# A transformer block: copying the first heads within SBUF and refilling the wait ahead of attention

### What does this kernel compute?

```python
mod = (_silu(L0_c) @ L0_wmod).reshape(L0_c.shape[0], 6, 1, -1)
sa, ca, ga, sb, cb, gb = (mod[:, i] for i in range(6))
ga = (2 * (ga >= 0) - 1) * jnp.maximum(jnp.abs(ga), 0.25)
h = _layernorm(x, axis=-1) * (1 + ca) + sa
# attention: q, k, v = h @ W.T; rotary on q and k; softmax(q k / 8, causal) v; @ Wo.T
x = x + ga * attention(h)
h = _layernorm(x, axis=-1) * (1 + cb) + sb
x = x + gb * ffn(h)
```

### Which lines change?

The keys' head 0 and the queries' heads 0 and 1 no longer go through the spill: ten (and for head 1 four more) small SBUF to SBUF copies, issued by SyncE's queue, bring them to `kT_h`, `kT_l` and `qT`. The rotated halves of items 0 and 1 are split as soon as each is there. The two steps of the key tiles go in another order, each waiting only for its half of the input. Tiles 8 and 9 (a fourth query tile pair) and six modulation products are worked ahead of the periods; the last two products follow in period -3. Batch 1's rows are transposed and modulated in periods 11 and 13, the gates in 19 and 23 instead of 2 and 4, and the gates' small operations go from VectorE to GpSimd. Matmuls on a zero tile (`warm`) stand ahead of the first products. ScalarE's queue issues fewer loads.

```diff
-SPLIT_AT = [None] * 5 + [-2, -1, 1, 3, 5, 7, 8, 9, 11, 13, 14, 18, 20, 24, 28] + [30 + 2 * i + 2 * (i > 3) for i in range(FFN_CHUNKS)]
+SPLIT_AT = [None] * 6 + [-1, 1, 3, 5, 7, 8, 9, 11, 13, 14, 18, 20, 24, 28] + [30 + 2 * i + 2 * (i > 3) for i in range(FFN_CHUNKS)]
...
-BEFORE = 16
+BEFORE = 20
 
 
 def steps_before(n):
 
-    return BEFORE + 2 * (n - FIRST_PERIOD) if n <= 0 else min(BEFORE + 6 + n + n // 2, 2 * len(TILES))
+    return max(BEFORE, min(22 + 2 * n if n < 0 else 22 + n + n // 2, 2 * len(TILES)))
...
+XN2_AT, GATES_AT = (11, 13), (19, 23)
...
-        xn2 = over(ph, [P, T, D])
+        xn2 = chunk_space(w_l, FFN_CHUNK, [P, T, D])
...
+        def by_head(eng, dst, it, part, c, head):
+
+            return eng.dma_start(dst, rot16[head:P:4, it, part, c, :])
+
+        def query_half(eng, part, c, head):
+            at = part * HD + c * HW
+            by_head(eng, qT[at:at + HW, head, :], 1, part, c, head).then_inc(q_first[head], 16)
...
                 rows = spill[it].rearrange("(r j) s -> r j s", j=4)
                 if kind == "q":
                     wait(sp, s_done, 12 * (n - 1))
-                    sp.dma_start(qT[:, q_slot(n, 0):q_slot(n, 0) + G, :], rows).then_inc(q_landed[n % 2], 16)
+                    first = 2 if it == 1 else 0
+                    at = q_slot(n, 0)
+                    sp.dma_start(qT[:, at + first:at + G, :], rows[:, first:]).then_inc(q_landed[n % 2], 16)
                 else:
                     wait(sp, s_done, 48 * (n - 1))
+                    first = 1 if it == 0 else 0
                     for at in (0, HD):
-                        sp.dma_start(kT_h[at:at + HD, n % 2, :, :], rows[0:HD]).then_inc(k_landed[n % 2], 16)
-                    sp.dma_start(kT_l[0:HD, n % 2, :, :], rows[HD:P]).then_inc(k_landed[n % 2], 16)
+                        sp.dma_start(kT_h[at:at + HD, n % 2, first:, :], rows[0:HD, first:]).then_inc(k_landed[n % 2], 16)
+                    sp.dma_start(kT_l[0:HD, n % 2, first:, :], rows[HD:P, first:]).then_inc(k_landed[n % 2], 16)
...
             sp.dma_start(xs[:, 0:T, :], xv[:, 0:T, :]).then_inc(ld_x, 16)
-            for i in range(2):
-                load_chunk(i)
+            load_chunk(0)
+            sp.dma_start(xs[:, T:2 * T, :], xv[:, T:2 * T, :]).then_inc(ld_x1, 16)
+            load_chunk(1)
             sp.dma_start(cos_sb[:, :], cos).then_inc(ld_rope, 16)
             sp.dma_start(sin_sb[:, :], sin).then_inc(ld_rope, 16)
-            for i in range(2, 5):
-                load_chunk(i)
+            load_chunk(2)
+            load_chunk(3)
+            for i in range(1, 3):
+                sp.dma_start(wm[:, i], wmod[:, :, 512 * i:512 * (i + 1)]).then_inc(ld_mod2, 16)
+            load_chunk(4)
+            load_chunk(5)
             sp.dma_start(gate_sb[:, :, :], gateT).then_inc(ld_ffn, 16)
+            for c in range(2):
+                sp.wait_ge(high_first, c + 1)
+                for at in (0, HD):
+                    by_head(sp, kT_h[at + c * HW:at + (c + 1) * HW, 0, 0, :], 0, 0, c, 0).then_inc(k_first, 16)
+            for c in range(2):
+                sp.wait_ge(low_first, c + 1)
+                by_head(sp, kT_l[c * HW:(c + 1) * HW, 0, 0, :], 0, 1, c, 0).then_inc(k_first, 16)
             spill_item(0)
+            for c in range(2):
+                sp.wait_ge(high_first, 3 + c)
+                query_half(sp, 0, c, 0)
+            for c in range(2):
+                sp.wait_ge(low_dve, c + 1)
+                query_half(sp, 1, c, 0)
+            spill_item(1)
+            for part in range(2):
+                for c in range(2):
+                    query_half(sp, part, c, 1)
+            load_chunk(6)
+            fetch_item(1)
             fetch_item(0)
-            spill_item(1)
-            fetch_item(1)
-            load_chunk(5)
-            load_chunk(6)
             spill_item(2)
             fetch_item(2)
...
+            def warm(count):
+
+                z = causal[:, 0:S - P].bitcast(F16)
+                for _ in range(count):
+                    pe.matmul(ps[:, 1, :], z[:, 0:P], z[:, P:P + S], start=True, stop=True)
+
+            pe.wait_ge(k_ones, 2)
+            warm(12)
...
-            modulation(range(4))
+                return mm
+
+            def modulation(chs, bank):
+                modulation_products(chs, bank).then_inc(mod_mm, 1)
+
+            modulation(range(4), PV_BANK)
             pe.wait_ge(s_const, 1)
+            warm(3)
...
-                transpose_rows(k, k, xn, xnT_mm, 0)
+                transpose_rows(k, 2 * k, xn, xnT_mm, 0)
+            warm(4)
...
-                bank = {0: 6, 1: 7, 2: 2, 3: 3, 4: 6, 5: 7, 6: 0, 7: 1}.get(i, MISC_BANK + i % 2)
+                bank = {0: 6, 1: 7, 2: 2, 3: 3, 4: 6, 5: 7, 6: 4, 7: 5, 8: 2, 9: 3}.get(i, MISC_BANK + i % 2)
                 ch = CHUNK_OF[kind, n % 2 if kind != "q" else n % KVH]
+                if b == 0:
+                    pe.wait_ge(hl_first, s + 1 if i < 2 else DK)
...
                 if f == 0:
-                    pe.wait_ge(q_landed[u % 2], 16 * (u // 2 + 1))
-                    if m % 16 == 0:
+                    if m < 2:
+                        pe.wait_ge(q_first[m], 64)
+                    else:
+                        pe.wait_ge(q_landed[u % 2], 16 * (u // 2 + 1))
+                    if m == 0:
+                        pe.wait_ge(k_first, 96)
+                    elif m == 4 or m % 16 == 0:
                         pe.wait_ge(k_landed[sg % 2], 48 * (sg // 2 + 1))
-                    if m < 2:
-                        pe.wait_ge(vl_ready, 2)
+                if m == 0 and f == 1:
+                    pe.wait_ge(mod_sb, 2)
...
+                if m == 0:
+                    pe.wait_ge(mod_sb, 3)
+                if m - 1 in XN2_AT:
+                    pe.wait_ge(hT_ready, DK + XN2_AT.index(m - 1) + 1)
+                if m - 1 in GATES_AT:
+                    pe.wait_ge(g_ready, GATES_AT.index(m - 1) + 1)
...
-            for step in range(BEFORE):
+            for step in (0, 2, 1, 3, *range(4, 16)):
                 project(step)
             pe.wait_ge(ld_mod2, 32)
-            pe.wait_ge(mod_sb, 1)
-            modulation(range(4, 12))
-            pe.wait_ge(direct_out, 2)
-            for k in range(DK):
-                transpose_rows(k, 2 + k, xn2, xnT_mm, T)
+            project(16)
+            modulation_products((4,), 1)
+            project(17)
+            modulation_products((5,), 1)
+            project(18)
+            modulation_products((6, 7), 1)
+            project(19)
+            modulation((8, 9), 1)
...
-                if n in (2, 4):
+                if n in XN2_AT:
                     pe.wait_ge(normed, n + 1)
-                    gates_transposed(n // 2 - 1, PV_BANK)
+                    transpose_rows(XN2_AT.index(n), PV_BANK, xn2, xnT_mm, T)
+                if n in GATES_AT:
+                    pe.wait_ge(normed, n + 1)
+                    gates_transposed(GATES_AT.index(n), PV_BANK)
...
             act.dma_start(wm[:, 0], wmod[:, :, 0:512]).then_inc(ld_mod, 16)
-            act.dma_start(xs[:, T:2 * T, :], xv[:, T:2 * T, :]).then_inc(ld_x1, 16)
-            for i in range(1, 3):
-                act.dma_start(wm[:, i], wmod[:, :, 512 * i:512 * (i + 1)]).then_inc(ld_mod2, 16)
...
+            def first_high(it, c):
+
+                act.wait_ge((rope_dsub, rot_dve)[c], it + 1)
+                act.activation(rot_h[:, it, c, :], rot[:, it, c, :], ACT.Copy).then_inc(high_first, 1)
+
             chunk_high(0)
+            root(0, 1)
             chunk_high(1)
-            root(0, 1)
             act.wait_ge(mod_add, 1)
-            modulate(0, 0)
+            modulate(0, 0, 0)
+            modulated_high(0, 0)
+            root(1, 2)
+            modulate(0, 1, 2)
+            modulated_high(1, 2)
             chunk_high(2)
             chunk_high(3)
-            root(1, 2)
+            chunk_high(4)
             act.wait_ge(c_silu, 1)
             act.activation(c_e[:, :, :], c_sb[:, :, :], ACT.Exp).then_inc(c_exp, 1)
-            rotated_high(0)
-            rotated_high(1)
-            tile_out(6)
-            tile_out(7)
-            chunk_high(4)
-            rotated_high(2)
-            modulate(1, 2)
+            for c in range(2):
+                first_high(0, c)
+            chunk_high(5)
+            for c in range(2):
+                first_high(1, c)
+            for i in range(6, 10):
+                tile_out(i)
...
-                if n in (1, 3):
-                    gates_wide(n // 2)
-                if n in (2, 4):
-                    gates_out(n // 2 - 1, PV_BANK)
+                if n in XN2_AT:
+                    modulate(1, XN2_AT.index(n), PV_BANK)
+                if n - 1 in XN2_AT:
+                    second_high(XN2_AT.index(n - 1))
+                if n + 1 in GATES_AT:
+                    gates_wide(GATES_AT.index(n + 1))
+                if n in GATES_AT:
+                    gates_out(GATES_AT.index(n), PV_BANK)
...
```

(177 more changed lines are left out.)

9 lines of the change are left out of this document (3 added, 6 removed).

### What does the profiler show before the change?

How to read it: one execution, slowest core, us unless ns; L and a number is a source line. 1 busy time by engine, 2 the same in 40 slices (tenths; PEclk the granted TensorE clock), 3 DMA queues, 4 the chain that set the end, 5 groups by cost and what they waited for, 6 DMA issues and landing times.

```text
span 476.8 us, 12257 instructions
## 1 busy us (share of the span) xinstructions
PE 438.2 (92%) x4492; PEld 315.1 (66%) x4492; DVE 368.7 (77%) x1012; ACT 349.5 (73%) x638; POOL 336.0 (70%) x276
## 2 busy tenths in 40 slices
PE   3796989999999999999999998998989997989995
PEld 3372666787878788877878786776856453545563
DVE  3588778889888889888888998988766659446477
ACT  3434899999989989889989989979816465653341
POOL 4125679999759987669999986854314885474792
PEclk9985999999999999999999999999999999999999
DMA  8226333576624375523257432364120000000001
GB/s 291 84 80 208 111 110 92 118 201 151 178 45 135 90 180 144 149 63 114 67 166 167 136 84 73 70 185 83 23 44 1 2 0 0 2 1 1 23 22 45
DMA packets 57275, 44.58 MB, mean 94 GB/s; under 512 B 36608, under 2 KB 48896, under 8 KB 57216
## 3 DMA queue, kind: packets, MB, share of 16 engines
q1 hardware_dynamic: 55728, 41.70, 32.3%
q10 hardware_dynamic: 1488, 2.10, 1.2%
HBM read 23.87 MB, written 11.53 MB: 74 GB/s over the span
## 4 chain that ended last, share of the span: by engine, by line
PE 59%; ACT 13%; DVE 12%; POOL 7%; issue 6%; DMA 1%; SPq 0%; DVEq 0%; ACTq 0%; POOLq 0%
PE ps L498 11%; PE ps L424 8%; PE ps L426 8%; PE ps L425 8%; PE ps L480 5%; PE ps L482 5%; ACT prob L883 3%; PE ps L518 3%; PE ps L522 3%; PE ps L520 3%; ACT ph L890 3%; PE ps L724 2%; PE ps L698 2%; ACT rot L862 1%; DMA wst<-chunks 1%
## 5 line engine op out<-in xcount | busy, mean ns | idle before, releaser
L1225 DVE CUSTOM_DVE_ANT_0 prob<-ps,causal 128x512 f32<-128x512 f32 (+3 forms) x256 | 117.7, 484 | 9.6 <-PE ps L482 7.8
L883 ACT ACTIVATE prob<-prob,least 128x512 f32<-128x512 f32 (+3 forms) x256 | 122.5, 555 | 0.6 <-DVE least L1225 0.6
L1233 DVE SCALAR_TENSOR_TENSOR pl<-ps,ph 128x512 f16<-128x512 f32 (+1 forms) x128 | 105.1, 821 | 20.7 <-ACT ph L890 17.0
L890 ACT ACTIVATE ph<-ps 128x512 f16<-128x512 f32 (+1 forms) x128 | 87.3, 703 | 22.8 <-PE ps L498 20.2
L480 PE MATMUL ps<-kT_h,qT 128*128 128x512 f16 (+3 forms) x256 | 76.9, 303 | 6.5 <-DMA qT<-spill 3.4
L498 PE MATMUL ps<-ident,prob 128*128 128x128 f32 x640 | 81.4, 274 | 1.3 <-DVE pl L1233 0.9
L482 PE MATMUL ps<-kT_l,qT 128*128 128x512 f16 (+3 forms) x256 | 70.6, 303 | 0.0
L498 PEld LDWEIGHTS ps<-ident,prob 128*128 128x128 f32 x640 | 68.7, 141 | 2.4 <-DVE pl L1233 1.3
L518 PE MATMUL ps<-vh,ph 128*128 128x65 f16 x640 | 64.9, 194 | 0.5 <-DVE pl L1233 0.4
L520 PE MATMUL ps<-vl,ph 128*128 128x64 f16 x640 | 64.9, 193 | 0.0
L522 PE MATMUL ps<-vh,pl 128*128 128x65 f16 x640 | 64.8, 193 | 0.0
(11 more groups left out here) (190 smaller groups left out, 1010.3 us busy)
## 6 DMA issues: line engine op xcount, KB each, us to landing
spill<-rot SPq DMA_DIRECT2D x20, 512.0 KB, 3.4
qT<-spill SPq DMA_DIRECT2D x16, 512.0 KB, 3.4
wst<-chunks SPq DMA_DIRECT2D x30, 256.0 KB, 3.7
kT_h<-spill SPq DMA_DIRECT2D x8, 256.0 KB, 3.9
oT<-wmod ACTq DMA_DIRECT2D x3, 512.0 KB, 11.5
kT_l<-spill SPq DMA_DIRECT2D x4, 256.0 KB, 5.0
raw<-chunks SPq DMA_DIRECT2D x4, 256.0 KB, 4.7
out<-xs SPq DMA_DIRECT2D x4, 256.0 KB, 2.1
```

The lines of the kernel that those rows point to most:

```text
L883: act.activation(prob[:, m % 2, c], prob[:, m % 2, c], ACT.Exp, bias=least[:, m % 2, qt:qt + 1], scale=-1.0).then_inc(exp_done, 1)
L890: act.activation(ph[:, m % 2, c], ps[:, PT_BANK:PT_BANK + 3, :].rearrange("p a b -> p (a b)")[:, c], ACT.Copy, scale=PROB_SCALE).then_inc( ...
L1225: ins = dve.tensor_tensor_reduce(prob[:, m % 2, at:at + w], ps[:, bank, off:off + w], causal[:, S - w:S], -1.0 / HD ** 0.5, 3.0e38, ALU.ad ...
L1233: dve.scalar_tensor_tensor(out=pl[:, m % 2, c], in0=ps[:, PT_BANK:PT_BANK + 3, :].rearrange("p a b -> p (a b)")[:, c], scalar=PROB_SCALE, ...
```

### What were the times without the change?

| what | value |
| --- | --- |
| median of 3 runs | 476.53 us (476.27 to 478.54) |
| the profiled execution: own time, span | 478.57 us, 476.8 us |
| TensorE (PE) busy | 438.2 us, 92% |
| VectorE (DVE) busy | 368.7 us, 77% |
| ScalarE (ACT) busy | 349.5 us, 73% |
| GpSimd (POOL) busy | 336.0 us, 70% |

### Faster or slower?

Change in run time: -1.4%.

| | kernel before | changed kernel |
| --- | --- | --- |
| median, first job | 476.59 us (476.27 to 478.54, 4 runs) | 470.3 us (469.36 to 472.57, 4 runs) |
| ratio, first job | | 0.9858 (95% interval 0.982 to 0.9896) |
| median, second job, same kernels | 477.76 us (7 runs) | 472.39 us (4 runs) |
| ratio, second job | | 0.9894 (0.9879 to 0.9908) |
| profiled execution of the first job: span | 476.8 us | 467.6 us |

The change made the kernel 5.4 to 6.3 us faster by the medians; 12.5 us were forecast. The profiled executions differ by more, 9.2 us of span.

The account below looks back on a forecast made before the run. Attention's 64 heads keep TensorE and ScalarE nearly fully busy, so gain was possible only ahead of the first scores. From 476.5 us, 13 and 1 gained and 2.5 lost gave 465, lowered to 464 us, range 459 to 470.

Parts of the forecast that it names:

- Both terms: Ahead of the first scores: query rotation ending near 25 instead of 30.64; direct copy path instead of 13 us; scores about 13 us sooner.
- The work put into the wait: Ahead of the first scores: TensorE and VectorE have work until about scores near 30 to 31, so no more gain expected.
- the way in which the kernel could have become slower: SyncE's queue: ten copies and spill run serially at 3.35 us each, scores near 54, kernel about 489 us; slower 0.04.
- credited 1 us there: Right behind the first scores: matmuls at the faster pace give about 1 us more.
- The forecast for the key projection: Key projection before the first rotation: twelve matmuls need about 2.6 us instead of 5.3; chain begins 2 to 3 us sooner.
- The loss in the full periods: Periods receiving batch 1's work: transposes, four ScalarE passes and the bank that values wait for cost about 2.5 us.
- the gates only change periods: Gates moved from periods 2 and 4 to 19 and 23: they only change periods, with no term in the sum.
- The theory that they would be cheap in the first periods: Follow-up's theory A, gates in periods 2 and 4: heads 3 to 6 lose 0.5 us at most, kernel 468 to 469.5.
- The sum: Whole kernel: 476.5 - 13 - 1 + 2.5 = 465 us.
- the last step, from 465 to 464: Whole kernel: leaning a little lower than the sum, to 464 us, as the start may gain more.

### Why was the prediction right in direction and twice too large?

**The gain comes from the earlier start of attention, and without the copies none of it is left.** The first scores started 12.7 us sooner, 30.87 us instead of 43.58. The forecast was 13: some 5.6 us because the rotation of the queries would end near 25 us, and the rest because the copies replace the way through DRAM. Both terms came. The rotation ended at 25.16 us; and with the first heads sent through DRAM again and all else left as changed, the first scores started at 37.64 us and the kernel took 477.34 us, 0.9991 of the kernel before, where the changed kernel took 0.9858 and 0.9894 in two jobs. So the copies carry 6.8 us of the earlier start, and the other 5.9 us are used up further on: without the copies the lead was 5.3 us at head 11 and 0.6 at head 24. The work put into the wait did reach about as far as forecast: TensorE stood only 1.05 us before the first scores. And the ten copies did not run one after another at 3.35 us each, the way in which the kernel could have become slower: most were issued 0.6 us apart, and each landed some 2 us later.

**The step that failed is what lies right behind the first scores.** The forecast credited 1 us there, for matmuls at the faster pace, and took attention to run on from its new start as it had from the old one. Instead the first head took longer from its first scores to its end: 15.01 and 15.46 us in two executions, against 13.37 before. A fourth item (one of queries) was projected ahead of attention, and since the schedule derives an item's rotation from the period of its projection, the rotation on GpSimd moved from periods -1 to 2 into periods -3 to 0. ScalarE works in program order; in period -1 it came to split that item and waited 1.5 us (2.35 in the other execution) for GpSimd, VectorE waited for ScalarE, and TensorE stood 2.11 us (3.53). With that one rotation put back two periods the first head took 10.24 us, and the kernel 469.06 us instead of 472.39 in the same job: 3.3 us of the missing gain. TensorE's pace differed between these traces too, but it does not set the end of the wait: GpSimd ended this rotation 12.8 us after the first scores in both, at a granted clock of 1.00 and of 0.52. The forecast read the diff for what it moved into the later, full periods, but not for what the earlier projection drags along.

**The pace.** The credit of 1 us for it did not come either. After the first scores the granted clock fell to 0.52 of full speed from 35 to 40 us, at the lower of its two levels for nearly all of that stretch, and the kernel before had been at 0.55 from 45 to 50 us, right behind its first scores: no difference to credit. With the rotation put back it was 1.00 from 30 to 50 us in the one execution that was traced; whether the rotation's place has to do with that is open. The forecast for the key projection did hold: 0.22 us a matmul, and the first rotation 5.2 us sooner. What the dummy matmuls' part of this head start is worth at the end, the times cannot tell from zero: without them the first rotation started at 19.87 us (with them at 17.04 and 18.23 in two executions), and the kernel took 0.9890 of the kernel before, between the 0.9858 and 0.9894 with them.

**The loss in the full periods was sized well.** For batch 1's transposes and modulation 2.5 us were forecast; heads 11 to 15 took 2.75 and 2.6 us longer than before, and 18.93 us again, as before, once that work was left out. That the gates only change periods held too: back in periods 2 and 4 they cost heads 0 to 11 1.85 us and saved 2.1 us between heads 15 and 24, and the kernel took 472.37 us, 0.9883 of the kernel before, again between the two ratios with the gates late. The theory that they would be cheap in the first periods fell.

**The base.** The sum took its terms from one profiled execution and subtracted them from the median of 476.5 us, but that execution had taken 478.57. From its own time the same sum gives 467 us. That the terms were larger in this execution than in the others is an inference; the others were not traced. And the last step, from 465 to 464 because the start might gain more, rested on no row.

Together: 12.5 us were forecast (464 us, with 470 as the upper end), and the medians show 5.4 to 6.3; the first of them, 470.3 us, lies just past that end. In the two profiled executions the terms are 12.7 us gained at the first scores, 1.6 lost in the first head, 3.0 gained up to head 11 (the gates are gone from there), 2.75 lost to batch 1's rows and 2.1 to the gates in their new periods; 9.2 us remain, against a sum of 11.5 before the last step. The term that is wrong is the first head: 1 us of gain in the forecast, 1.6 us of loss in the rows. From 9.2 to 6.3 us it is the choice of executions, 2.0 us above the median before and 0.9 below it after. What the low pace behind the first scores would cost without the wait on the rotation was not measured by itself.

### What carries over to other kernels?

When work is done earlier, follow everything that the schedule derives from its position: here a tile moved into idle time brought its rotation into the first periods, on another engine, and an engine that works in order met it too soon. Price a change from one head or stage to the next in both traces, since a lead won at the start is real only if it is still there some stages later. And take the profiled execution's own time as the base of a sum that is read from its rows.

### What did the runs show of the hardware?

**One kernel, two lengths of the same wait.** Two executions of the changed kernel differ by 3.1 us at head 63, and all of it arises by head 1; 1.25 us of it is there at the first scores (30.87 and 32.12). Their waits on the rotation left TensorE idle for 2.1 and 3.5 us; after the longer one its granted clock was 0.66 from 48 to 51 us, and ten transposes took 2.34 us; after the shorter it stayed at 1.00. The runs of the first job go with their mean clock: 469.36 us at 0.988, 469.6 at 0.987, 470.99 at 0.984, 472.57 at 0.980; that they differ by the same wait is not shown. The Trainium skill ("TensorE: Matmul & The Clock Gate", part 1) says that the moment at which the pace changes varies between runs of one kernel; these two executions agree, with a granted clock of 0.90 and 0.80 over their first 17 us.

**The granted clock says nothing before the engine's first change of pace.** Without the dummy matmuls the profile gives 1.00 from 0 to 17 us, while key matmuls start 0.42 us apart there, twice the 0.22 of the later ones. With them it gives 0.90 in the same stretch, and 0.22:

```profile
0.00:17.00 17.00, 13.83 (x57) 7.24 (x58) 11.37 (x43) 9.47 (x15) 6.29 (x22) 0.90 0.79 278
```

In the kernel before it is the same: 1.00 from 15 to 20 us, and 0.43 us a matmul. Early in a kernel the distance of the matmuls is the measure.

**VectorE and GpSimd on the same rows.** A subtraction and an addition of the rotation, equal in shape, and GpSimd's splits, on the timeline of the changed kernel:

```profile
16.78 3.39 POOL L1581 TENSOR_TENSOR w_l<-wst,w_h 128x512 f16<-128x512 f32 x3 [5.50 <-DVE w_l L1227]
...
19.43 1.28 DVE L1269 TENSOR_TENSOR rot<-rot,raw 128x512 f32<-128x512 f32 x1
...
20.75 0.69 DVE L1272 TENSOR_TENSOR rot<-rot,raw 128x512 f32<-128x512 f32 x1
...
23.74 0.69 DVE L1269 TENSOR_TENSOR rot<-rot,raw 128x512 f32<-128x512 f32 x1
```

The subtraction, which begins while GpSimd splits a chunk, takes 1.28 us, and the addition, after GpSimd has ended at 20.17, takes 0.69. So does the same subtraction of the next item, at 23.74, with GpSimd idle. The Trainium skill ("SBUF — State Buffer", section "SBUF: two separate sides") says that an operation of VectorE with two SBUF inputs and one of GpSimd that reads SBUF exclude each other for a whole instruction; the trace agrees: the slow subtraction ended at 20.71, 0.54 us after GpSimd, which is 0.59 us lost on the path to the first scores.

**Small copies in one queue overlap.** The copies of 32 KB landed 2.2 us (median, queries) after their issue and were issued mostly 0.6 us apart (1.6 and 1.0 us at two of them), so ten of them with a spill between took 9.5 us from the first issue at 21.40 to the first scores at 30.87, and not ten times the 3.35 us that the forecast's worst case gave each. The issues themselves still cost something: VectorE had ended the last half of the query at 26.55 us, and its copy was issued only at 28.95, in its turn behind the spill and three other copies.
